# Decoder block with top-2 routed experts, one core: result rows scattered to their tokens' places in DRAM and fetched by plain loads, instead of stored by tile and gathered by index

**Trace summary.** The page is one execution under the profiler, slowest core; times in us unless marked ns, Lnnn a source line. Parts: engine busy times, 40 slices in busy tenths (PEclk is TensorE's granted clock), DMA queues, the critical chain, the costliest instruction groups (busy, mean ns, idle before and its releaser), DMA issues. The chain is left out here.

```text
span 1424.2 us, 21814 instructions
## 1 busy us (share of the span) xinstructions
PE 1141.9 (80%) x7496; PEld 855.8 (60%) x7496; DVE 879.5 (62%) x2210; ACT 462.4 (32%) x825; POOL 551.8 (39%) x982
## 2 busy tenths in 40 slices
PE   5789878293997998898798899799798789858670
PEld 2455457272865766676676676586586567647440
DVE  5787846564656666766755865766676635454364
ACT  4575744211313323312412422421321335213110
POOL 3242443038037327426425534633622110040655
PEclk9798989596999999999999999999899989989785
DMA  6544331601001301301201210210111522234565
GB/s 153 161 125 136 128 110 62 214 1 59 16 1 53 108 1 38 111 8 38 101 23 38 77 43 23 76 63 23 44 46 34 222 80 91 67 119 130 152 191 168
DMA packets 83771, 118.80 MB, mean 83 GB/s; under 512 B 28816, under 2 KB 63888, under 8 KB 81488
## 3 DMA queue, kind: packets, MB, share of 16 engines
q1 hardware_dynamic: 76752, 98.53, 21.1%
q0 software_dynamic: 6912, 18.88, 4.1%
HBM read 66.39 MB, written 51.00 MB: 82 GB/s over the span
## 5 line engine op out<-in xcount | busy, mean ns | idle before, releaser
L921 ACT ACTIVATE arena<-bank 128x512 f32<-128x512 f32 (+1 forms) x318 | 167.2, 544 | 555.5 <-PE bank L556 134.3
L1428 DVE SCALAR_TENSOR_TENSOR arena<-arena,param 128x512 f32<-128x512 f32 x144 | 106.2, 749 | 38.9 <-ACT arena L944 35.3
L415 PE MATMUL bank<-hsT,wt 128*128 128x512 f32 x192 | 102.6, 693 | 26.1 <-ACT hsT L921 26.1
L1307 POOL TENSOR_TENSOR arena<-arena 128x126 f32<-128x126 f32 (+22 forms) x217 | 91.3, 421 | 49.4 <-DVE arena L1519 33.4
L1366 POOL DMA_INDIRECT arena<-slots_y,arena x64 | 62.2, 971 | 87.2 <-DMA slots_y<-arena 53.4
L1291 POOL COPY arena<-arena 32x128 f32<-32x128 f32 x128 | 50.6, 395 | 108.6 <-DVE arena L1509 102.7
L1248 POOL DMA_INDIRECT slots_x<-arena x64 | 63.6, 995 | 74.3 <-DVE arena L1707 57.1
L649 PEld LDWEIGHTS bank<-arena 128*128 128x128 f32 x768 | 88.6, 192 | 5.8 <-issue 5.7
L842 PE MATMUL bank<-arena 128*128 x312 | 90.3, 416 | 0.1
L1309 POOL TENSOR_TENSOR arena<-arena 128x126 f32<-128x126 f32 (+22 forms) x217 | 82.9, 382 | 17.0
L649 PE MATMUL bank<-arena 128*128 128x128 f32 x768 | 89.3, 275 | 0.0
(11 more groups left out here) (263 smaller groups left out, 2761.7 us busy)
## 6 DMA issues: line engine op xcount, KB each, us to landing
arena<-slots_x SPq DMA_DIRECT2D x78, 128.0 KB
slots_y<-arena SPq DMA_DIRECT2D x78, 128.0 KB
xt<-x_in SPq DMA_DIRECT2D x16, 512.0 KB, 4.8
kq_T<-kq SPq DMA_DIRECT2D x8, 1024.0 KB, 3.8
kq<-kq_T SPq DMA_DIRECT2D x8, 1024.0 KB, 5.6
arena<-ffn_in SPq DMA_DIRECT2D x7, 768.0 KB, 4.0
vT<-v_T SPq DMA_DIRECT2D x8, 514.0 KB
hs_T<-hsT SPq DMA_DIRECT2D x8, 512.0 KB, 4.3
```

Of the source, the lines that this page charges most:

```text
L415: last = mm(o[:, :], wgt("kqv"[j // 2], c, D)[:, (j % 2) * P:(j % 2 + 1) * P], hsT[:, c, :], start=c == 0, stop=c == CK - 1)
L921: free(act.activation(out_, in_, func, **kw), name)
L1307: own.link(pool.tensor_tensor(tmp, rows32[:, m0:, k].unsqueeze(2).broadcast_to([P, nm, k]), units[:, 0:k, k].unsqueeze(1).broadcast_to([P, ...
L1428: ins = V.scalar_tensor_tensor(cv[:, k % 4, :], pre[:, j, d:d + GT], param[:, at + d:at + d + 1], cv[:, k % 4, :], ALU.mult, ALU.add)
```

**Starting point.**

| | before |
|---|---|
| time, median of 3 runs | 1426.13 us (1425.99 to 1427.24) |
| profiled execution, its own time | 1425.98 us |
| its span in the trace | 1424.2 us |
| busy: PE, DVE, ACT, POOL | 1141.9, 879.5, 462.4, 551.8 us |
| indirect gathers of results (line 1366) | 64 |
| indirect scatters of rows and pads (lines 1248 and 1256) | 64 and 16 |
| plain loads of tiles, plain stores of results | 78 and 78, of 128 KB |

**Computes.**

```python
        def _mlp(x, gw, uw, dw):
            return jax.nn.silu(x @ gw.T) * (x @ uw.T) @ dw.T
        ...
        scores = jax.nn.sigmoid(logits.astype(jnp.float32))
        topw, topi = jax.lax.top_k(scores, K)
        topw = (topw / (topw.sum(-1, keepdims=True) + 1e-08)).astype(x.dtype)
        out = jnp.zeros_like(xf)
        for e in range(E):
            m = topi == e
            sel = m.any(axis=-1)
            cnt = m.sum()
            wmean = (topw * m).sum() / jnp.maximum(cnt, 1).astype(topw.dtype)
            y = _mlp(xf, expert_gate_w[e], expert_up_w[e], expert_down_w[e])
            out = out + jnp.where(sel[:, None], y * wmean, jnp.zeros((), x.dtype))
        out = out.reshape(b, s, h)
        out = out + _mlp(x, shared_gate_w, shared_up_w, shared_down_w)
        return out
    ...
    x = x + _L0_ffn_ref(_layernorm(x, axis=-1), ...)
```

**Change tried.** A row in the slots becomes 258 values wide: 256 of data, then the number of its destination (twice the token number) and the number of the token's first expert. For each tile VectorE makes 128 destinations out of the two (one more than the number if the tile's expert isn't the first one; rows of no token go to a spill area), and GpSimd scatters the tile's result rows straight to `results`, where the two results of a token lie side by side. SyncE then fetches the results of 128 tokens with one plain load of 256 KB. `ys` has 8 buffers instead of 4. The scatters of the last group and the pads are interleaved with the placing of tiles, and the combines start at the same tile step but then stand at every step, 18 of them before the end of the steps in place of 15. The diff, cut to its core:

```diff
@@ -44,12 +44,15 @@
 NTILE = tuple(LEN[h] * T * 2 + E - 1 for h in range(PARTS))
 TILE0 = (0, NTILE[0], NTILE[0] + NTILE[1])
 
-PIECES = tuple(s for s in range(TILE0[1] + 5, TILE0[2] + 1) if s % 6)
+PIECES = tuple(s for s in range(TILE0[1] + 6, TILE0[2] + 1))
...
+
+ROW = D + 2
+YS = 8
 assert E * max(REGION) + E - 1 <= 256
 
...
-        slots_x = [nc.dram_tensor(f"slots_x{h}", (SLOTS, D), F32, kind="Internal").ap() for h in range(PARTS)]
-        slots_y = [nc.dram_tensor(f"slots_y{h}", (NTILE[h] * P, D), F32, kind="Internal").ap() for h in range(PARTS)]
+        slots_x = [nc.dram_tensor(f"slots_x{h}", (SLOTS, ROW), F32, kind="Internal").ap() for h in range(PARTS)]
+        results = nc.dram_tensor("results", (2 * NG * GT + TILE0[PARTS] * P, D), F32, kind="Internal").ap()
...
         slot_f = take(NG * T, 2)
-        result_at = take(NG * T, 2).bitcast(I32)
-        shift = take(PARTS, E)
+        token_no = take(T)
+        expert_no = take(E)
+        tile_e = take(TILE0[PARTS])
...
+        N_TABLES_MADE = 1 + 1 + PARTS + 1 + 3 + 3 + 8
...
+            once(pool.memset(pad_row_[:, :], 0.0))
+            once(pool.memset(pad_row_[:, D:D + 1], float(4 * NG * GT * P)))
+            once(pool.memset(pad_row_[:, D + 1:], -1.0))
...
+                numbers(token_no, [[2 * P, T]], channel=2)
+                numbers(expert_no, [[1, E]])
+                numbers(spill, [[P, TILE0[PARTS]]], base=2 * NG * GT, channel=1)
...
@@ -1241,21 +1256,25 @@
                     pool.memset(tile_pow8.rearrange("p (w k) -> p w k", k=8)[:, :, k:k + 1], float(8 ** k))\
                         .then_inc(sem("tables_made"), 1)
 
-            def scatter(i):
+            def scatter(i, between=None):
                 pool.wait_ge(sem("slots_ready"), i + 1)
                 for t in range(T):
                     for k in range(2):
+                        if between:
+                            between(1)
                         pool.indirect_dma_start(
                             slots_x[PART[i]][:, :],
                             bass.IndirectOffsetOnAxis(ap=slot_at[:, i * T + t, k:k + 1], axis=0),
                             xn_f[:, t, :], None).then_inc(sem(f"scattered{PART[i]}"), 16)
 
-            def pads(h):
+            def pads(h, between=None):
                 pool.wait_ge(sem("tiles_ready"), h + 1)
                 for e in range(E):
+                    if between:
+                        between(1)
                     pool.indirect_dma_start(
                         slots_x[h][:, :], bass.IndirectOffsetOnAxis(ap=pad_at[h][:, e:e + 1], axis=0),
-                        const[:, 0:D], None).then_inc(sem(f"padded{h}"), 16)
+                        pad_row_[:, :], None).then_inc(sem(f"padded{h}"), 16)
 
             def front_rows(i):
 
@@ -1346,30 +1365,27 @@
             pool.wait_ge(phase, N_PHASE)
             for i in range(NG):
                 body(i, i - 1 if i else None, i + 1 < NG)
+
+            placed_ = [0]
+
+            def place(k_):
+                for _ in range(k_):
+                    n = placed_[0]
+                    placed_[0] += 1
+                    drained(pool, f"y.{n}")
+                    pool.wait_ge(sem("dest_ready"), n + 1)
+                    pool.indirect_dma_start(
+                        results[:, :], bass.IndirectOffsetOnAxis(ap=dest[:, n % YS:n % YS + 1], axis=0),
+                        ys[:, n % YS, :], None).then_inc(sem(f"ys{n % YS}_stored"), 16)
+
             norm_scale(1, "x", 2 * NG - 1)
             scatter(NG - 2)
+            place(20)
             norm_scale(1, "x", 2 * NG)
-            scatter(NG - 1)
-            pads(PARTS - 1)
-
-
-            def gather(i):
-                h = PART[i]
-                if i == FIRST[h]:
-                    pool.wait_ge(sem("results_placed"), h + 1)
-                    for k in range(T):
-                        pool.wait_ge(sem(f"ys{k}_stored"), 16 * len(range(k, TILE0[h + 1], T)))
-                for t in range(T):
-                    if i >= 2:
-                        pool.wait_ge(sem("gathered_used"), (i - 2) * T + t + 1)
-                    for k in range(2):
-                        pool.indirect_dma_start(
-                            gathered[:, i % 2, t, k, :], None, slots_y[h][:, :],
-                            bass.IndirectOffsetOnAxis(ap=result_at[:, i * T + t, k:k + 1], axis=0))\
-                            .then_inc(sem(f"gathered{i % 2}{t}"), 16)
-
-            for i in range(NG):
-                gather(i)
+            place(7)
+            scatter(NG - 1, place)
+            pads(PARTS - 1, place)
+            place(TILE0[PARTS] - placed_[0])
 
         @block.vector
         def _(dve):
...
                 after(last)
+                step(V.tensor_scalar(xn_f[:, :, D], token_no, float(2 * GT * i), None, ALU.add))
+                step(V.scalar_tensor_tensor(slot, rank[:, i * T:(i + 1) * T, :], 0.0,
+                                            expert_no.unsqueeze(1).broadcast_to([P, T, E]), ALU.is_equal, ALU.mult))
                 mine = slot_f[:, i * T:(i + 1) * T, :]
                 link(V.tensor_reduce(mine.rearrange("p t k -> p k t"), picked, AX.X, ALU.add))
+                link(V.tensor_reduce(xn_f[:, :, D + 1], slot, AX.X, ALU.add))
                 done(V.tensor_copy(slot_at[:, i * T:(i + 1) * T, :], mine), "slots_ready")
 
...
                                      ends[:, 1, :].unsqueeze(1).broadcast_to([P, NJ, E]), ALU.is_ge))
                 link(V.tensor_reduce(tile_of[:, 0, :], past, AX.X, ALU.add))
+                step(V.tensor_copy(tile_e[:, TILE0[h]:TILE0[h + 1]], tile_of[:, 0, 0:NTILE[h]]))
                 step(V.scalar_tensor_tensor(tile_of[:, 1, :], tile_of[:, 0, :], float(E - 1), tile_pow8,
                                             ALU.min, ALU.mult))
...
                 dve.sem_inc(sem("tiles_ready"), 1)
-
-            def results_at(h):
-
-                tt = slice(FIRST[h] * T, FIRST[h + 1] * T)
-                n_ = LEN[h] * T
-                mine = scratch.rearrange("p (k t e) -> p k t e", k=2, e=E)[:, :, 0:n_, :]
-                for k in range(2):
-                    last = step(V.scalar_tensor_tensor(mine[:, k, :, :], rank[:, tt, :], float(k),
-                                                       shift[:, h, :].unsqueeze(1).broadcast_to([P, n_, E]),
-                                                       ALU.is_equal, ALU.mult))
-                after(last)
-                own_ = slot_f[:, tt, :].rearrange("p t k -> p k t")
-                both = picked.rearrange("p k t e -> p k (t e)")[:, :, 0:n_]
-                link(V.tensor_reduce(both, mine, AX.X, ALU.add))
-                link(V.tensor_tensor(own_, own_, both, ALU.add))
-                link(V.tensor_copy(result_at[:, tt, :], slot_f[:, tt, :]))
-                dve.sem_inc(sem("results_placed"), 1)
 
             def body(i, x, ahead):
...
 
             def result(n):
                 o = filled(dve, f"y.{n}")
-                if n >= T:
-                    dve.wait_ge(sem(f"ys{n % T}_stored"), 16 * (n // T))
-                free(V.tensor_copy(ys[:, n % T, :], o[:, 0:D]), f"y.{n}")
+                if n >= YS:
+                    dve.wait_ge(sem(f"ys{n % YS}_stored"), 16 * (n // YS))
+                at_ = dest_f[:, n % YS:n % YS + 1]
+                k = step(V.scalar_tensor_tensor(at_, xin[:, n % 8, D + 1:D + 2], tile_e[:, n:n + 1],
+                                                xin[:, n % 8, D:D + 1], ALU.not_equal, ALU.add))
+                free(V.tensor_copy(ys[:, n % YS, :], o[:, 0:D]), f"y.{n}")
+                after(k)
+                done(V.tensor_tensor(dest[:, n % YS:n % YS + 1], at_, spill[:, n:n + 1], ALU.min), "dest_ready")
 
             def tile_step(n):
...
@@ -1986,7 +1992,7 @@
 
             def combine(i, t):
                 acc = facc[i]
-                dve.wait_ge(sem(f"gathered{i % 2}{t}"), 32 * (i // 2 + 1))
+                dve.wait_ge(sem(f"gathered{i % 2}{t}"), 16 * (i // 2 + 1))
                 if i < NG - 2 and t == 0:
                     dve.wait_ge(sem(f"acc{i}_loaded"), 16)
...
@@ -2068,7 +2074,6 @@
             steps(4)
             weights()
             steps(12)
-            results_at(PARTS - 1)
             steps(TILE0[2] + 1 - at_step[0])
             combines(NG * T - combined[0])
 
...
 
+            sp.wait_ge(sem("tables_made"), N_TABLES_MADE)
             for h in range(PARTS):
                 none = slots_x[h][E * REGION[h] * P:(E * REGION[h] + E - 1) * P, :]
                 sp.dma_start(none.rearrange("(t p) d -> p t d", p=P),
-                             const[:, 0:D].unsqueeze(1).broadcast_to([P, E - 1, D])).then_inc(ffn_stored, 16)
+                             pad_row_[:, :].unsqueeze(1).broadcast_to([P, E - 1, ROW])).then_inc(ffn_stored, 16)
             def load_experts():
 
...
             def load_tile(n):
                 if n >= 8:
                     filled(sp, f"xT.{n - 8}")
```

(71 more changed lines are left out.)

**After the run.** Faster: a run takes 2.2% less time than it did.

| | before | after |
|---|---|---|
| time, median of 8 runs each | 1426.26 us (1424.15 to 1427.45) | 1394.94 us (1391.97 to 1397.68) |
| ratio after / before | | 0.9783, 95% interval 0.9771 to 0.9795 |
| span of the profiled execution | 1424.2 us | 1394.6 us |

A forecast was written before the change was run, and what follows sets the result against it. From about 1300 us on, the prediction took handoffs and GpSimd's indirect DMAs as the bound, not an engine's arithmetic. Its terms, -12 -4 -4 -9 +4 = -25 us, gave 1401 us, range 1380 to 1421.

The forecast's parts named there:

- three places of the gain: From about 1300 us on: the start of the gathers, the remaining tile steps, and the tail behind the last result copy.
- five terms of the sum: Gathers' start -12 us, remaining steps -4, load before tile 55 -4, tail -9, costs of scatters and added work +4.
- The slow start of the gathers: Results 56 to 60, beside the first sixteen gathers: plain loads remove most of 16.6 us, less some 5 us; 12 us saved.
- The other tile steps: Results 60 to 77: about 2.3 us a step instead of 2.55 us, with fewer packets and no gather waits; 4 us saved.
- The load ahead of tile 55: Before tile 55: SyncE no longer waits for results before issuing loads, so a late load's landing goes; about 4 us saved.
- The tail: Last result copy to the end: 28 us instead of 37.5 us, without the sixteen last gathers; 9 us saved.
- The price of the scatters: 78 result scatters replacing 64 gathers, sixteen sharing GpSimd with the last group's; with longer rows and VectorE operations, 4 us lost.
- The counter-case: All 78 steps: if dense indirect DMAs slow handoffs, scatters cost 0.6 us a step, 47 us; about 1444 us; slower given 0.09.

**Why the prediction was right, and where its sum was off.**

The change was predicted to bring the kernel from 1426 us to 1401 us, with 1380 to 1421 as the range; it measured 1394.94 us against 1426.26 us, ratio 0.9783 (0.9771 to 0.9795). Results are numbered from 0 in the order of their copies on VectorE. The direction and the three places of the gain were right. All five terms of the sum were off in size: the gains came to 44.4 us in place of 29 us, and the costs to 14.8 us in place of 4 us. That the total is only 6 us off is in part luck, since these errors of 15 and 11 us offset each other.

**The main cause.** The kernel before had 64 gathers by index that GpSimd had to issue one after another, each 0.97 us plus a gap of 0.3 us, and that could not start before the 55th of 78 tile results was stored, at 1320.0 us. That stream ended at 1416.0 us, and the last landing and the last combines and store followed it. 64 gathers at 1.25 us are 80 us of these 96 us; most of the rest GpSimd waited for combines to free its buffers. The stream also slowed the tile steps beside it. With plain 256 KB loads in their place, and the indirect DMAs moved to the results, where each is issued as soon as its tile is done, GpSimd's last indirect DMA begins 1.2 us after the last tile result. With the gathers replaced by plain loads of the same bytes from the same engine and queue (so without the permutation of the rows), the kernel before took 1385.18 us against 1426.84 us; with gathers of a quarter of the bytes it took 1427.37 us. So it is the number of indirect DMAs issued in a row that cost the time, and not their traffic. The run with plain loads kept the 4 result buffers and the 15 early combines of the kernel before and took 67.4 us from result 54 to the end (65.6 us after the change, 107.2 us before), so the 8 buffers and the other places of the combines aren't what gained.

**The slow start of the gathers: right, mis-sized.** The burst of the first sixteen gathers was said to hold up results 56 to 60, and 12 us were expected back. The stretch of results 54 to 60 gave 16.4 us (26.4 us to 10.0 us). The allowance of some 5 us for the wait on the first fetches and the 2 MB issued at once wasn't needed in this stretch: VectorE stood idle for 0.78 us before the first combine. Part of it falls due later. SyncE issues the next tile load only behind the eight fetches, it takes 5.33 us to land where the load of tile 55 takes 2.10 us, and VectorE stands idle for 2.47 us:

```profile
1341.59 5.33 DMA arena<-slots_x
```

```profile
1349.19 0.29 DVE L1956 TENSOR_TENSOR arena<-bank,arena 128x128 f32<-128x128 f32 x1 [2.47 <-ACT arena L1148]
```

Recovering this stretch alone brought little. When a memset after each of the first sixteen gathers spaced them to 1.8 us, the stretch took 11.4 us, and the total was 1426.6 us against 1429.38 us for the kernel before on the same chip. Twenty later gathers then stood in one unbroken row and stalled the steps there (results 60 to 77 took 58.8 us in place of 43.3 us), and the last gather was issued at 1415.09 us in both kernels. The memsets themselves put the seventeenth gather 4.3 us later, so this run doesn't show what the stretch would be worth at no such price; with the change the stream behind it goes too.

**The other tile steps: mis-sized.** Expected were 4 us from 2.3 us a step between results 60 and 77; it was 9.2 us, 2.0 us a step. The steps before were held up here too, by shorter rows of gathers: with plain loads from GpSimd in their place the stretch took 31.2 us in place of 43.3 us (34.1 us after the change). In this stretch VectorE's timeline after the change has the copies 1.84 us apart with no idle time for ten steps on end, 1.0 us of each being the combine. So VectorE is the limit in these steps now.

**The load ahead of tile 55: right, mis-sized.** SyncE was said to issue it earlier, since it no longer waits for results, for 4 us. It does: before the change the load was issued 5.5 us after the copy of result 48, after it 2.7 us. Results 48 to 54 took 12.5 us in place of 15.3 us, the same 2.8 us. What keeps the load late beyond that is SyncE reading the second part's tile list just ahead of it, over 4 us in both kernels (1302.62 to 1306.9 us and 1314.36 to 1319.0 us). The copy of result 48 on VectorE and the chain that ended last, before and after:

```profile
1301.74 0.41 DVE L1967 COPY arena<-bank 128x256 f32<-128x256 f32 x1
```

```profile
1302.62 0.27 SPq L2247
...
1306.76 0.15 SPq L2247
```

```profile
1316.47 0.42 DVE L1971 COPY arena<-bank 128x256 f32<-128x256 f32 x1
```

```profile
1314.36 0.28 SPq L2253
...
1318.71 0.26 SPq L2253
1319.16 2.10 DMA arena<-slots_x
```

**The tail: mis-sized.** What stands behind the last result was put at 28 us after the change, 9 us less than before. It was 21.5 us, 16.0 us less (37.5 us to 21.5 us). The work left was over-estimated: VectorE still had seven combines of part 0 to do while the last scatter landed, stood idle for 1.94 us until the first loads of part 1 were there, and ended its last combine 18.1 us behind the last result's copy.

```profile
1381.90 1.01 DVE L1999 SCALAR_TENSOR_TENSOR xt<-arena,xt 128x256 f32<-128x256 f32 x2 [1.94 <-DMA arena<-results]
```

The gathers there before were also under-counted, as sixteen. The trace before has 23 after the last result copy at 1386.7 us, the sixteen of the last two groups and seven of earlier ones: 23 times 1.25 us is 28.8 us of the 37.5 us. With only the sixteen gathers of groups 6 and 7 replaced by plain loads, the tail was 23.3 us and the total 1416.98 us against 1429.38 us.

**The price of the scatters: the largest error.** All costs together were put at 4 us; ahead of result 54 the kernel loses 12.0 us net and 14.8 us without the 2.8 us gained at tile 55. With the result scatters replaced by plain stores, results 27 to 54 took 71.6 us in place of 84.4 us, and the total was 1382.05 us against 1429.38 us, a ratio of 0.9664 where the change itself has 0.9783. The 12.8 us stand where the scatters are interleaved with the last group's sixteen scatters and pads and GpSimd falls behind. Its timeline after the change, and ScalarE's beside it:

```profile
1293.19 0.96 POOL L1377 DMA_INDIRECT results<-arena  x1 [0.30 <-issue]
1294.46 0.96 POOL L1275 DMA_INDIRECT slots_x<-rows_of_no_token,arena  x1 [0.30 <-issue]
...
1302.06 0.96 POOL L1275 DMA_INDIRECT slots_x<-rows_of_no_token,arena  x1 [0.30 <-issue]
```

```profile
1295.63 0.28 ACT L1148 ACTIVATE arena<-bank 128x128 f32<-128x128 f32 x1 [2.44 <-issue]
1300.63 0.39 ACT L930 ACTIVATE arena<-bank 128x256 f32<-128x256 f32 x1 [4.73 <-issue]
1304.84 0.28 ACT L1148 ACTIVATE arena<-bank 128x128 f32<-128x128 f32 x1 [3.82 <-remote]
```

Here the indirect DMAs stand 1.27 us apart and ScalarE stalls as it did before beside the gathers. The prediction had read that mechanism and priced it only where it disappears, not where the change makes it anew. With the sixteen scatters and pads in one row and the result scatters behind them, the stretch took 80.0 us, so the order is worth some 4 us; the rest stays with a row that the waiting result scatters lengthen from 16 to 21 indirect DMAs. The row of sixteen itself is no work of the change. It stands in the kernel before as well, from 1246.6 to 1266.7 us, and ScalarE waits in it too:

```profile
1255.17 0.38 ACT L921 ACTIVATE arena<-bank 128x256 f32<-128x256 f32 x1 [7.12 <-issue]
```

2.7 us more are lost between results 0 and 27. They aren't the scatters': with plain stores that stretch took 98.7 us, with the scatters 98.5 us, before the change 95.8 us. Their cause was not taken apart.

**The counter-case.** The strongest way to a slower kernel was that scatters spread over all steps slow each of them by 0.6 us. They don't: from result 54 to result 60 a scatter is issued at every step, 1.6 to 1.7 us apart, and the steps take 1.62 to 1.72 us. With plain stores in place of these scatters the stretch is 10.0 us as well. It is the unbroken row at 1.27 us that slows, not the presence of indirect DMAs.

The 0.97 us that the profile shows for a gather must not be read as the time in which its data moves. The Trainium skill, page "Perfetto Trace Analysis", section "DMA Instruction — SWDGE (GPSIMD)", says that the end shown for a DMA of GpSimd is the end of descriptor generation and not of the data's movement. The traces agree: a gather of 256 B rows shows 975 ns in the mean, one of 1,024 B rows 971 ns, and the last gather of the kernel before shows 0.94 us where its transfer takes 2.54 us. So the 0.97 us are GpSimd's time for 128 row addresses, and a narrower row doesn't shorten them.

**What to carry to other kernels.**

Count the indirect DMAs that stand behind the last moment at which they may start, and multiply by the time from one to the next (here 64 at 1.25 us, 80 of the last 104 us): if that is near what is left of the kernel, the end hangs on it, and smoothing a stall that they cause on the way may bring little. Move the indexing to the side where it can be spread over the work, one per step, and let plain loads do the rest. Then check where the moved ones meet others already there, since an unbroken row of them stalls the engines beside it (here about 13 us between results 27 and 54).

**What the runs showed of the hardware.**

- An indirect DMA of 128 rows kept GpSimd for 0.97 us and came 1.25 us after the one before, with rows of 1,024 B and of 256 B alike. A plain load of 128 rows of 1,024 B, issued by the same engine, came every 0.55 us.
- In unbroken rows of ten to twenty such indirect DMAs, 1.25 to 1.27 us apart and beside tile steps that hand over between engines some five times each, ScalarE's longest wait for nothing that the profile names was 4.7 to 11.0 us. In the rows of ten scatters and pads, sixteen gathers and twenty gathers the last such wait ended 1.8 to 3.6 us after the row. With the indirect DMAs 1.6 us apart or more nothing of this was seen between results 54 and 60, nor in a row of sixteen plain loads from the same engine. Rows of six or seven scatters of earlier groups, between 480 and 1060 us and beside other work, show no such wait of ScalarE over 1.5 us.
- Why the other engines wait stays open. It isn't the data's traffic, since a quarter of the bytes gave the same 26.4 us. Nor does the loading of code show: from 1322 to 1342 us in the kernel before the DMA queues that moved anything were only these two (packets, MB, share of 16 engines), and no instruction queue:

```profile
q0 software_dynamic: 764, 2.08, 34.8%
q1 hardware_dynamic: 1167, 1.06, 16.2%
```

- Whether the number of row addresses or the index read is what counts was not tried.
